# Graph attention layer: adjacency work one tile later, the hand-over rearranged, masks of two pairs in one instruction

### Which function is being tuned?

```python
# N = 4096 nodes, D = 1024, H = 16 heads, DH = 64; adj is 4096 x 4096 of 0 and 1, all in f32
seq = (x @ W_seq).reshape(N, H, DH)
score1 = einsum('nhd,d->hn', seq, a1)
score2 = einsum('nhd,d->hn', seq, a2)
scores = leaky_relu(score1[:, :, None] + score2[:, None, :], 0.2)
scores = scores + (1.0 - adj)[None] * -65500.0
attn = softmax(scores, axis=-1)
hidden = einsum('hij,jhd->ihd', attn, seq).reshape(N, D) @ W_out + b_out
out = layernorm(x + elu(hidden), axis=-1)
```

### Which lines change?

ScalarE, VectorE and TensorE do the adjacency work of a block one tile later in their programs (`turned` names the groups of a tile), and the last block has four groups behind tile 31 where it had two. The second x tile is loaded amid W_seq and its high and low parts are made before tile 0 is copied out; tile 0 is projected with both halves inside the loop over k; the first adjacency load waits for the seventh part of W_seq, where it waited for the fifth. In the hand-over the maxima of 31 tiles are taken ahead and merged with those of the last; the constants of the exponents go into ScalarE's activation (two of 512 elements, where there was one of 1024); the row factors `rowA` and `rowC` come behind the first masks. In the attention stage one VectorE instruction makes the masks of two pairs (twice the elements, half the count), the lead is 4 pairs, and the side work of `chunk` and `combine` is placed in steps of two pairs. Semaphore thresholds follow.

```diff
-AHEAD = 3
+AHEAD = 4
...
+def turned(t):
+    if t < 2:
+        return [], []
+    return ([2 * t - 4, 2 * t - 3], []) if t > 2 else ([], [0, 1])
...
             for k in range(KT):
+                if k == KT // 2:
+                    sp.dma_start(xin[:, 1, :], x_t[1, :, :]).then_inc(x_loaded[1], DMA)
                 sp.dma_start(w_raw[:, k, :], w_seq[k * P:(k + 1) * P, :]).then_inc(w_loaded[k], DMA)
-            sp.dma_start(xin[:, 1, :], x_t[1, :, :]).then_inc(x_loaded[1], DMA)
...
-            pool.wait_ge(w_loaded[KT // 2], DMA)
+            pool.wait_ge(w_loaded[KT - 2], DMA)
             pool.dma_start(adj_in[:, 0, :], adj_t[0, 0, :, :]).then_inc(adj_loaded[0], DMA)
...
-                first, back = (2, r - 1) if u == 0 else (0, r)
+                if u == 1 and t > 1:
+                    degrees(r, 1)
+                seq_copy(t, u, 0)
+                if 0 < t < NT - 1:
+                    x_high(t + 1, 1 - u)
+                mid, end = turned(t)
+                for n in mid:
+                    adj_copy(n // 4, n % 4)
                 if u == 0 and t > 0:
-                    degrees(r, 1)
-                if t == 0:
+                    degrees(r, 0)
+                seq_copy(t, u, 1)
+                if t == 1:
                     degrees(0, 0)
-                seq_copy(t, u, 0)
-                if t + 1 < NT:
-                    x_high(t + 1, 1 - u)
-                if back >= 0:
-                    adj_copy(back, first)
-                    adj_copy(back, first + 1)
-                if t == 0:
                     degrees(0, 1)
-                if u == 1 and t + 1 < NT:
-                    degrees(r + 1, 0)
-                seq_copy(t, u, 1)
+                for n in end:
+                    adj_copy(n // 4, n % 4)
             x_high(0, 0)
             for k in range(KT):
                 act.wait_ge(w_loaded[k], DMA)
                 nc.scalar.activation(w_hi[:, k, :], w_raw[:, k, :], ACT.Copy, scale=W_SCALE)\
                     .then_inc(s.w_hi_made, 1)
+            x_high(1, 1)
             for t in range(NT):
                 project_tile(t)
-            for g in range(2, 4):
+            for g in range(4):
...
-            act.wait_ge(s.expin_made, 2)
-            nc.scalar.activation(colB[:, :, :, :], colB[:, :, :, :], ACT.Exp).then_inc(s.exp_made, 1)
+            act.wait_ge(s.ident_made, 5)
+            act.wait_ge(s.expin_made, 1)
+            for br, scale in enumerate((1.0, 0.2)):
+                nc.scalar.activation(colB[:, :, :, br], tmpa, ACT.Exp, scale=scale, bias=log_scale[:, 0:1])\
+                    .then_inc(s.exp_made, 1)
...
-            pairs(0, 0, 0, [2, 3])
-            act.wait_ge(s.expin_made, 4)
+            pairs(0, 0, 0, range(2, 8))
+            act.wait_ge(s.expin_made, 3)
             nc.scalar.activation(rowA, rowA, ACT.Exp).then_inc(s.exp_made, 1)
             nc.scalar.activation(rowC, rowC, ACT.Exp).then_inc(s.exp_made, 1)
             early, late = range(EARLY), range(EARLY, NQ)
-            pairs(0, 0, 0, range(4, NQ))
+            pairs(0, 0, 0, range(8, NQ))
             pairs(1, 0, 1, early)
...
-                if t % 2 == 0 and t > 0:
+                if t == 2:
+                    fix_adj(0)
+                elif t % 2 == 1 and t > 1:
                     fix_adj(t // 2)
                 scores(t, 0)
-                if t + 1 < NT:
+                if 0 < t < NT - 1:
                     x_low(t + 1, (t + 1) % 2)
-                if t == 0:
-                    fix_adj(0)
                 scores(t, 1)
...
+            x_low(1, 1)
             dve.wait_ge(s.a_loaded, 2 * DMA)
-            for t in range(NT):
+            for t in range(NT - 1):
                 project_tile(t)
+            dve.wait_ge(s.seq_reduced, 2 * NT)
+            dve.wait_ge(s.score_made, 4 * NT - 4)
+            nc.vector.tensor_reduce(stat[:, 0, :], s2[:, :, 0:NT - 1], AX.X, ALU.max).then_inc(s.stat_begun, 1)
+            nc.vector.tensor_reduce(stat[:, 1, :], smax[:, :, 0:NT - 1], AX.X, ALU.max).then_inc(s.stat_begun, 1)
+            project_tile(NT - 1)
             dve.wait_ge(s.seq_reduced, 2 * NT + 2)
             dve.wait_ge(s.score_made, 4 * NT)
-            nc.vector.tensor_reduce(stat[:, 0, :], s2[:, :, :], AX.X, ALU.max).then_inc(s.stat_made, 1)
-            nc.vector.tensor_reduce(stat[:, 1, :], smax[:, :, :], AX.X, ALU.max).then_inc(s.stat_made, 1)
+            dve.wait_ge(s.stat_begun, 2)
+            nc.vector.tensor_tensor(stat[:, 0, :], stat[:, 0, :], s2[:, :, NT - 1], ALU.max).then_inc(s.stat_made, 1)
+            nc.vector.tensor_tensor(stat[:, 1, :], stat[:, 1, :], smax[:, :, NT - 1], ALU.max).then_inc(s.stat_made, 1)
             dve.wait_ge(s.stat_reduced, 1)
             dve.wait_ge(s.s1T_written, 1)
             top = stat_r[:, 0, :].unsqueeze(2).to_broadcast([P, H, NT])
-            nc.vector.tensor_tensor(tmpa[:, 1, :, :], s2[:, :, :], top, ALU.subtract).then_inc(s.den_step, 1)
+            nc.vector.tensor_tensor(tmpa, s2[:, :, :], top, ALU.subtract).then_inc(s.expin_made, 1)
             nc.vector.tensor_scalar(amax[:, :], stat_r[:, 1, :], 1e-30, None, ALU.max).then_inc(s.den_step, 1)
+            dve.wait_ge(s.expin_made, 1)
+            nc.vector.tensor_scalar(ns2[:, :, :], s2[:, :, :], -1.0, None, ALU.mult).then_inc(s.ginv_made, 1)
             dve.wait_ge(s.den_step, 1)
-            nc.vector.tensor_scalar(colB[:, :, :, 0], tmpa[:, 1, :, :], math.log(V_SCALE), None, ALU.add)\
-                .then_inc(s.expin_made, 1)
-            nc.vector.tensor_scalar(colB[:, :, :, 1], tmpa[:, 1, :, :], 0.2, math.log(V_SCALE),
-                                    ALU.mult, ALU.add).then_inc(s.expin_made, 1)
-            dve.wait_ge(s.den_step, 2)
             nc.vector.reciprocal(ginv[:, :], amax[:, :]).then_inc(s.ginv_made, 1)
-            nc.vector.tensor_tensor(tmpa[:, 0, :, :], s1[:, :, :], top, ALU.add).then_inc(s.den_step, 1)
-            nc.vector.tensor_scalar(ns2[:, :, :], s2[:, :, :], -1.0, None, ALU.mult).then_inc(s.ginv_made, 1)
-            dve.wait_ge(s.den_step, 3)
-            dve.wait_ge(s.s1rep_written, 1)
-            nc.vector.tensor_scalar(rowA, tmpa[:, 0, :, :], 0.8, 0.0, ALU.mult, ALU.min)\
-                .then_inc(s.expin_made, 1)
-            nc.vector.tensor_scalar(rowC, tmpa[:, 0, :, :], -0.8, 0.0, ALU.mult, ALU.min)\
-                .then_inc(s.expin_made, 1)
-            dve.wait_ge(s.exp_made, 1)
-            dve.wait_ge(s.ginv_made, 1)
+            nc.vector.tensor_tensor(tmpr, s1[:, :, :], top, ALU.add).then_inc(s.den_step, 1)
+            dve.wait_ge(s.exp_made, 2)
+            dve.wait_ge(s.ginv_made, 2)
...
+            def make_pos(four):
+                g, head, part, row, q = four
+                dve.wait_ge(s.cmp_dve, NQ // 2 * g + q // 2 + 1)
+                dve.wait_ge(s.cmp_act, 3 * NQ // 2 * g + 3 * (q // 2) + 3)
+                both = state[:, q % RING:q % RING + 2, :, :].rearrange("p s j c -> p (s j) c").bitcast(U32)
+                edges = adjT[:, 2 * q:2 * q + 4, bass.ds(part * BN, BN)].bitcast(U32)
+                nc.vector.scalar_tensor_tensor(out=both, in0=both, scalar=SIGN4, in1=edges,
                                                op0=ALU.bitwise_xor, op1=ALU.bitwise_and)\
-                    .then_inc(s.pos_made, 1)
-            def make_neg(pair):
-                g, head, part, row, q = pair
-                if q >= RING:
-                    dve.wait_ge(s.neg_used, (NQ - 3) * g + released(q - RING))
-                elif g > 0:
-                    was = q - RING + NQ
-                    if was < NQ - 2:
-                        dve.wait_ge(s.neg_used, (NQ - 3) * (g - 1) + released(was))
-                    else:
-                        dve.wait_ge(s.bank_ready, 2 * g)
-                dve.wait_ge(s.pos_made, NQ * g + q + 1)
-                nc.vector.tensor_scalar(neg[:, q % RING, :, :].bitcast(U16),
-                                        state[:, q % RING, :, :].bitcast(U16),
+                    .then_inc(s.pos_made, 2)
+            def make_neg(four):
+                g, head, part, row, q = four
+                slot_free(g, q + 1)
+                dve.wait_ge(s.pos_made, NQ * g + q + 2)
+                nc.vector.tensor_scalar(neg[:, q % RING:q % RING + 2, :, :].bitcast(U16),
+                                        state[:, q % RING:q % RING + 2, :, :].bitcast(U16),
                                         SIGN2, 1, ALU.bitwise_and, ALU.logical_shift_right)\
-                    .then_inc(s.neg_made, 1)
+                    .then_inc(s.neg_made, 2)
...
-                    at = q - (AHEAD if done is not None else AHEAD + 6)
-                    for n in {0: [0], 1: [1, 2], 2: [3], 3: [4], 4: [5, 6], 5: [7], 6: [8]}.get(at, []):
+                    at = q - (AHEAD if done is not None else AHEAD + 4)
+                    for n in {0: [0], 2: [1, 2, 3], 4: [4, 5], 6: [6, 7, 8]}.get(at, []):
                         chunk(n, *new)
                 if done is not None:
```

(110 more changed lines are left out.)

### What did one profiled run look like?

One profiled execution on the slowest core, in us unless ns is written; L12 is line 12 of the kernel. 1 busy time (PEld: TensorE's weight loads), 2 busy tenths in 40 slices (PEclk: granted clock), 3 DMA queues, 4 the chain that ended last, 5 costly groups with the idle time before them and its releaser, 6 DMA issues.

```text
span 2653.9 us, 87446 instructions
## 1 busy us (share of the span) xinstructions
PE 2594.7 (98%) x36620; PEld 2222.1 (84%) x36620; DVE 2369.8 (89%) x4456; ACT 2081.2 (78%) x1998; POOL 142.6 (5%) x149
## 2 busy tenths in 40 slices
PE   7999997999999999999999999999999999999998
PEld 3455555999999999999999999999999999944443
DVE  6776678999999999999999999999999999766666
ACT  5656566899999999999999999999999999622222
POOL 3342003000000000000000000000000000000000
PEclk9999998999999999999999999999999999999999
DMA  8786672111111111111211111111111111455554
GB/s 246 199 224 170 167 176 66 33 38 39 37 32 45 32 37 37 40 37 32 45 32 37 37 40 37 32 45 33 37 38 40 37 28 37 115 143 154 155 147 130
DMA packets 319529, 204.68 MB, mean 77 GB/s; under 512 B 280848, under 2 KB 281360, under 8 KB 315280
## 3 DMA queue, kind: packets, MB, share of 16 engines
q1 hardware_dynamic: 298512, 127.21, 19.8%
q0 software_dynamic: 7040, 41.95, 7.2%
q10 hardware_dynamic: 13824, 33.56, 3.3%
HBM read 164.13 MB, written 55.31 MB: 83 GB/s over the span
## 4 chain that ended last, share of the span: by engine, by line
PE 73%; issue 15%; DMA 6%; POOL 2%; DVE 2%; ACT 1%; ACTq 0%; SPq 0%; POOLq 0%; DVEq 0%
PE ps L965 69%; DMA adj_in<-in_adj 6%; PE ps L902 1%; PE ps L903 1%; PE ps L904 1%; ACT adj_in L438 1%; POOL adj_odd L344 0%; POOL rstd L420 0%; DVE prod L598 0%; ACT seq_o L455 0%; POOL rhs L404 0%; POOL vbuf L397 0%; DMA adjT<-in_L_gnn_W_seq 0%; PE ps L920 0%; DVE xT_lo L588 0%
## 5 line engine op out<-in xcount | busy, mean ns | idle before, releaser
L503 ACT ACTIVATE state<-s1row,s 128x1024 int8<-128x1024 f32 x1536 | 1617.5, 1138 | 45.4 <-PE ps L965 45.4
L965 PE MATMUL ps<-rhs,state 128*128 128x130 f16 x16384 | 1220.2, 220 | 15.0 <-DVE neg L720 15.0
L965 PE MATMUL ps<-rhs,neg 128*128 128x130 f16 x16384 | 1221.6, 220 | 2.9 <-DVE neg L720 2.9
L965 PEld LDWEIGHTS ps<-rhs,state 128*128 128x128 fp8e4 x16384 | 1003.8, 97 | 15.6 <-issue 15.5
L965 PEld LDWEIGHTS ps<-rhs,neg 128*128 128x128 fp8e4 x16384 | 1003.6, 97 | 3.3 <-issue 3.0
L705 DVE SCALAR_TENSOR_TENSOR state<-state,adjT 128x512 uint32<-128x512 uint32 x1024 | 703.8, 688 | 26.9 <-ACT state L503 24.3
L720 DVE TENSOR_SCALAR neg<-state 128x1024 uint16<-128x1024 uint16 x1024 | 429.8, 425 | 0.0
L692 DVE TENSOR_SCALAR state<-s1row,s 128x1024 uint8<-128x1024 f32 x512 | 384.3, 751 | 0.0
L902 PE MATMUL ps<-w_hi,xT_hi 128*128 128x512 f16 x512 | 197.0, 385 | 24.2 <-DVE xT_lo L588 19.7
L528 ACT ACTIVATE ev<-ps 128x1040 f32<-128x1040 f32 x128 | 132.8, 1037 | 88.6 <-PE ps L965 88.6
L903 PE MATMUL ps<-w_lo,xT_hi 128*128 128x512 f16 x512 | 197.0, 385 | 0.0
(11 more groups left out here) (95 smaller groups left out, 1693.6 us busy)
## 6 DMA issues: line engine op xcount, KB each, us to landing
s1row<-s_d SPq DMA_DIRECT2D x63, 512.0 KB, 4.0
xin<-in_x SPq DMA_DIRECT2D x32, 512.0 KB, 4.7
adj_in<-in_adj POOLq DMA_DIRECT2D x16, 1024.0 KB, 14.7
adj_odd<-in_adj POOLq DMA_DIRECT2D x16, 1024.0 KB, 10.5
seq_d<-seq_o ACTq DMA_DIRECT2D x64, 256.0 KB, 3.8
hid_d<-vbuf SPq DMA_DIRECT2D x128, 128.0 KB, 2.4
xres<-in_x SPq DMA_DIRECT2D x32, 512.0 KB, 5.0
out<-ybuf ACTq DMA_DIRECT2D x32, 512.0 KB, 5.0
```

The costliest lines, as they stand in the source:

```text
L503: nc.scalar.activation(state[:, slot, jj, :].bitcast(I8), s1row[:, slot_row, :], ACT.Sign, scale=-1.0, bias=ns2[:, head, j:j + 1]).then_in ...
L965: return nc.tensor.matmul(ps[:, k, br * V2:(br + 1) * V2], m[:, sl, jj, k * P:(k + 1) * P].bitcast(F8), rhs[:, par, j, br, :], start=start ...
```

### How fast was the old version?

| | |
|---|---|
| Median of 3 runs | 2659.22 us (2655.44 to 2659.30) |
| Profiled execution, its own time / its span | 2655.74 us / 2653.9 us |
| Busy, share of the span | TensorE 98%, VectorE 89%, ScalarE 78%, GpSimd 5% |
| Granted TensorE clock, mean | 0.993 |
| TensorE matmul busy, 0 to 40 us | 21.45 of 40 us |
| TensorE matmul busy, 120 to 240 us and 240 to 360 us | 117.58 and 116.82 of 120 us |
| TensorE / VectorE / ScalarE busy, 600 to 1200 us | 600.00 / 593.59 / 563.93 of 600 us |
| Chain that ended last | PE 73%, issue 15%, DMA 6%; line 965 alone 69% |

### What happened to the run time?

Run time stayed within half a per cent, down by 0.34%.

The changed kernel takes 2646.78 us (median of 6 runs, 2645.67 to 2648.72) against 2656.65 us for the kernel before in the same comparison: ratio 0.9966, 95% interval 0.9956 to 0.9976, so 9.9 us or 0.37% less by the medians. It was predicted at 2646 us, between 2635 and 2655 us. The profiled execution took 2646.28 us with a span of 2644.1 us, 9.8 us shorter than the span before.

What follows compares the result with a forecast made beforehand. The prediction took TensorE to bound the kernel over most of its length. Projection 12 us, less 1 us for two more groups, plus 2 us in the hand-over made 13 us saved, so 2646 us, between 2635 and 2655 us.

Steps and rivals of the forecast that it cites:

- A few us per group: Attention stage: masks of two pairs at once take a few us per group off VectorE, nothing off TensorE; no gain expected.
- 12 us forecast: Projection stage: all adjacency work stands one tile later in the programs, so the projection can end about 12 us sooner.
- goes on as it was: Projection stage: the loop of adjacency loads, spaced 25.5 us, was to continue unchanged, with the adjacency itself no earlier.
- as long as two tiles take: Projection stage: the 25.5 us spacing of adjacency loads, each about 15 us long, was said to equal two tiles.
- Tile 1 was to begin 14 us earlier: Start of projection: both parts of the second x tile made right behind W_seq let tile 1 begin 14 us earlier.
- The forecast of 20 us: Start of projection: the second x tile's last low part ready near 18 us, so tile 1 can begin near 20 us.
- The hand-over: 2 us forecast: Hand-over: shorter VectorE work saves 1 us; masks two pairs at once, row factors behind them, save another 1 us.
- less 1 us for the two groups more: End of projection: the two more groups behind tile 31 give back up to 1 us.
- The second microsecond of the forecast: Hand-over: masks made two pairs at once, with row factors behind them, bring the first matmul another 1 us closer.
- it stays bound by the copies ahead of it: Hand-over: the exponential on ScalarE, begun at 434.59 us behind its copies, was to stay bound by them.
- The sum was 12 - 1 + 2 = 13 us: Whole kernel: 12 us from projection, less 1 us for two more groups, plus 2 us from hand-over; so 2646 us.
- The risk that was named: Attention: paired masks make TensorE wait 0.5 us at each of 64 group borders, costing 32 us, giving 2678 us.

### Why was the prediction right?

The prediction of 2646 us met the measured 2646.78 us, and the direction and its main mechanism were right; but two of its terms were off, and the start was not worth what it said. The main cause of the gain is that the projection stage, with its adjacency work one tile later and the second x tile ready early, ends 8.7 us sooner (417.76 us where it was 426.49 us).

**The attention stage gives nothing.** It was said that masks of two pairs at once spare VectorE some work and TensorE none, since TensorE was busy for all of 600 us there. Right for the time: with the masks changed alone the kernel took 2655.74 us against 2656.41 us (ratio 0.9989, 0.9979 to 1.0000), and from the first evacuation to the last it took 1831.6 us where it had been 1831.5 us. "A few us per group" off VectorE was wrong: its busy time fell by 0.32 us a group. Durations overstate what a merging saves. Instructions that follow each other on VectorE overlap: in the kernel before, a mask of 688 ns was followed by the next instruction after 0.60 us, one of 425 ns after 0.34 us. In the changed kernel the double ones of 1225 and 689 ns are followed after 1.14 and 0.60 us, so merging two saves 0.06 and 0.08 us, and not the 0.15 and 0.16 us by durations. Eight of each a group would make 1.1 us by the starts, which is still more than was measured. The regrouping costs the other instructions some of it: of two that need each other's result and had a mask between them, the second now follows at once and starts later. Behind the 128x1040 product with `row` the next one started after 1.16 us before and after 1.27 us in the changed kernel:

```profile
817.04 1.23 DVE L736 TENSOR_TENSOR ev<-ev,row 128x1040 f32<-128x1040 f32 x1
818.20 0.69 DVE L705 SCALAR_TENSOR_TENSOR state<-state,adjT 128x512 uint32<-128x512 uint32 x1
...
811.90 1.23 DVE L747 TENSOR_TENSOR ev<-ev,row 128x1040 f32<-128x1040 f32 x1
813.17 0.70 DVE L752 TENSOR_TENSOR ev<-ev 128x520 f32<-128x520 f32 x1
```

How much this makes in all was not measured by a run. The Trainium skill, "VectorE: DVE Perf Modes", section on the TRN2 errata, says that VectorE's operations out of SBUF pay a fixed cost on each instruction, whatever their size; the durations agree (1225 ns for twice the elements of 688 ns leaves 151 ns fixed), the starts show about half of it hidden.

**The projection ends a tile earlier behind its adjacency: 12 us forecast, 8.7 us measured.** With the projection part of the change alone the kernel took 2649.5 us against 2656.41 us (ratio 0.9971, 0.9958 to 0.9983), and in its profiled execution attention began at 436.29 us, in the changed kernel at 436.44 us. The stage is paced by a loop: an adjacency block is loaded, ScalarE counts its two halves, GpSimd issues the next. Before, 41.4 us passed from the last issue (385.06 us) to the last copy-out (426.49 us), because two whole tiles of x still stood behind the last block's first count (400.30 us); with the work one tile later one tile does (the count is at 403.89 us), and it is 28.3 us (389.47 to 417.76 us). That is 13.1 us less, and the mechanism as it was argued.

The step that failed is that the loop of adjacency loads "goes on as it was". It did not: its last issue came 4.4 us later, 389.47 us for 385.06 us, and 13.1 - 4.4 = 8.7 us is what was left. The loop started later, since all counting waits for the first tiles' turn: the first count moved from 25.20 to 40.96 us, and the block issued at 55.57 us before was issued at 64.08 us. Of these 8.5 us the loop had 4.4 us left at its last issue. Whether it always makes up half is open, as its length differs by up to 6.6 us between single executions of the eight kernels. Nor was its spacing of 25.5 us "as long as two tiles take": TensorE takes two tiles in 24.3 us where nothing holds it up, and in the changed kernel blocks with longer loads took up to 26.7 us.

**Tile 1 was to begin 14 us earlier: it began 11.1 us earlier, and that was lost again at once.** It began at 23.17 us, where it was 34.28 us. The forecast of 20 us had left out TensorE's own work: its last matmul for tile 0 started at 22.95 us, and the transposes of the second x tile, which its high part waits for, stand in that work, at 19.70 us. By the low part of the x tiles the lead was 11.2 us at tile 1, 8.0 us at tile 2 and 3.7 us at tile 3. ScalarE could not copy tile 1 out for 10.3 us, as the store of tile 0 was under way beside three adjacency loads. I had looked at who waits for the engines and not at what the loads in flight, with the DMA engines 93% busy in the first 40 us, would do to a store that came earlier. But this wait did not set the result, as far as one trace shows: with the second adjacency block held back until that store was done, tile 1 was copied out 3 us sooner and the loop started 5.5 us sooner, and in the profiled execution the projection still ended at 417.78 us (2646.32 us in all, ratio 0.9963, 0.9948 to 0.9977, which by itself does not shut out a gain of 3 us more).

**Neither half works alone.** The prediction summed over both and said nothing of it. The later adjacency alone measured 2658.29 us against 2656.41 us (ratio 1.0004, 0.9993 to 1.0015): it shortened the way from the last issue to the last copy-out by 13 us like the whole, but its loop ran 14.8 us later, because VectorE waited 10.2 us for the load of a1 and a2 and the second x tile stood behind that wait. The early start alone measured 2654.29 us (ratio 0.9992, 0.9983 to 1.0002): its last issue came 5.7 us earlier, but the end behind it stayed 42 us, and TensorE stood for 8.0 us in tile 1 before the first adjacency block. Together they are worth 7.7 us by the ratio of the run with both.

**The hand-over: 2 us forecast, less 1 us for the two groups more.** Measured, the lead grew from 8.7 us at the last copy-out to 9.7 us at the first attention matmul, which is that net 1 us. With the old hand-over behind the new projection the way from the last copy-out to the first attention matmul took 19.9 us, with the new one 18.7 us, and 19.6 us before: 1.2 us gained, 0.3 us given back. All of the gain lies ahead of the exponential, where the maxima of 31 tiles are taken in advance, so that two reductions of 0.69 us behind the last tile became two merges of 0.19 us: from the last copy-out to the start of the exponential it took 8.1 us before and 7.0 us in the changed kernel. The second microsecond of the forecast, by masks made two pairs at once and the row factors behind them, did not come: from the start of the exponential to the first attention matmul it took 11.5 us before and 11.7 us in the changed kernel. Of the exponential on ScalarE it was rightly said that it stays bound by the copies ahead of it. VectorE, with less to do meanwhile, now waits 1.39 us for it. The changed kernel's VectorE rows:

```profile
422.93 0.69 DVE L660 TENSOR_TENSOR rhs<-s,stat_r 128x512 f32<-128x512 f32 x1 [0.63 <-POOL stat_r L391]
...
426.18 0.23 DVE L670 TENSOR_SCALAR rhs<-rhs,ginv 128x16 f32<-128x16 f32 x1 [1.39 <-ACT rhs L516]
```

The sum was 12 - 1 + 2 = 13 us; the leads of the two traces add up to 8.7 + 1.0 + 0.1 = 9.8 us. That 13 us off the first median of 2659.22 us came out at 2646 us is luck in part: over six runs the kernel before has 2656.65 us, and the gain is 9.9 us, so a sum that was 3.1 us too large met a starting value that was 2.6 us too high. The risk that was named, masks in twos stopping TensorE at each of the 64 group borders, did not come: once attention has begun, its only wait is one of 4.2 us in group 0.

### What carries over to other kernels?

Where a loop of loads and counts paces a stage, write its end as two numbers: the time of the last issue, and the way from there to the end of the stage. A reordering may shorten the second and lengthen the first, and only their sum counts (here 13.1 us less and 4.4 us more). Before an engine is relieved of one wait at the start of a program, look for what stands behind it in order on the other engines, the small loads issued last above all; and where back-to-back instructions are merged, price the saving by the spacing of their starts and not by their durations, and look at what then stands next to each other.

### What did the runs show of the hardware that I had not expected?

**The adjacency loop is the load plus a constant.** In both kernels an issue follows the one before by the load's duration in the chain plus 10.2 us, as long as TensorE does not hold it back: 15.33 us gave 25.50 us (260.08 to 285.58 us, before), 15.94 us gave 26.16 us (188.17 to 214.33 us, changed), 16.13 us gave 26.36 us. In the kernel before a load of 14.10 us gave 24.26 us (360.80 to 385.06 us), which is the 24.3 us at which TensorE takes two tiles. So here each microsecond by which a 1 MB load lasts longer than about 14.1 us is a microsecond of the loop. What made some loads last 16 us and others 14 us is not shown.

**A load of 32 KB can take longer than one of 1 MB.** The a1/a2 loads, issued at 5.8 and 6.3 us, held VectorE until 28.36 us in the kernel with the later adjacency alone, behind the 4 MB of W_seq on the same queue and while adjacency loads issued from 11.4 us on were in flight. The chain of that kernel has the second of them:

```profile
6.26 22.08 DMA a_row<-in_L_gnn_a
```

The first took 11.6 us. The second landed at 28.3 us, behind a 1 MB adjacency load that was issued at 11.4 us and took 14.5 us. The Trainium skill, "DMA: Bandwidth & Descriptors", section "Queues, rings and completion order", says that each DMA engine takes turns between the queues that have work, a packet at a time, so a load that was issued earlier need not be done earlier; this row agrees, though no run here took the queues apart.

**A short stop of TensorE can cost more than itself.** In the kernel with the second block held back, 2.7 us without work before 90.6 us were followed by matmuls 0.43 us apart from 91.9 to 95.2 us (the lower of the clock's two levels, 1.2 GHz; 0.22 us is the upper, 2.4 GHz). In the changed kernel the stretch from 158 to 170 us, with one stop of 2.1 us, kept a granted clock of 1.00. In the kernel with the later adjacency and the second x tile split ahead, a stop of 4.05 us before 59.05 us was followed at once by matmuls 0.43 us apart, and the granted clock from 59 to 63 us was 0.50.
